# The order of the twenty-four matmuls of the tower's output product

**Trace summary.** One profiled execution on the slowest core, in us unless ns is written; L12 is line 12 of the kernel. 1 busy time (PEld: TensorE's weight loads), 2 busy tenths in 40 slices (PEclk: granted clock), 3 DMA queues, 4 the chain that ended last, 5 costly groups with the idle time before them and its releaser, 6 DMA issues. The chain is left out here.

```text
span 2505.9 us, 43979 instructions
## 1 busy us (share of the span) xinstructions
PE 2114.1 (84%) x13087; PEld 1666.7 (67%) x13087; DVE 1612.1 (64%) x4682; ACT 1338.5 (53%) x2662; POOL 730.1 (29%) x837
## 2 busy tenths in 40 slices
PE   3899999999999999868883685588988889888892
PEld 2788888888888888745562463355655556555782
DVE  4666666666666666356764675787877778676335
ACT  2445555555555544335554664587877778711330
POOL 5211111111111111032455565022222212256452
PEclk8999999999999999979986797699999899989896
DMA  6720010000000000023232433422222222152556
GB/s 110 179 35 5 7 34 1 8 11 27 1 8 3 1 1 0 11 81 59 44 61 55 120 98 128 145 81 79 77 73 59 57 78 83 27 149 103 162 168 240
DMA packets 212265, 167.47 MB, mean 67 GB/s; under 512 B 109185, under 2 KB 170161, under 8 KB 212081
## 3 DMA queue, kind: packets, MB, share of 16 engines
q1 hardware_dynamic: 192608, 121.80, 18.5%
q0 software_dynamic: 14240, 38.35, 4.9%
q10 hardware_dynamic: 5232, 5.14, 0.6%
HBM read 91.07 MB, written 74.14 MB: 66 GB/s over the span
## 5 line engine op out<-in xcount | busy, mean ns | idle before, releaser
L633 PE MATMUL psum_o<-w_s,hid_s 128*128 128x256 f32 x3072 | 384.1, 284 | 19.0 <-ACT hid L437 19.0
L619 PE MATMUL psum_h<-xn2T_s,w_s 128*128 128x512 f32 x1536 | 385.7, 401 | 7.0 <-ACT hid L437 3.7
L633 PEld LDWEIGHTS psum_o<-w_s,hid_s 128*128 128x128 f32 x3072 | 371.8, 188 | 26.9 <-issue 19.0
L436 ACT ACTIVATE hid_s<-psum_h,b 128x512 fp32r<-128x512 f32 x256 | 176.5, 690 | 338.9 <-PE psum_h L619 323.4
L619 PEld LDWEIGHTS psum_h<-xn2T_s,w_s 128*128 128x128 f32 x1536 | 283.3, 190 | 84.4 <-ACT hid L437 21.8
L2134 DVE CUSTOM_DVE_ANT_0 ra_z<-ra_psum_s,rhat 128x128 f32<-128x128 f32 (+3 forms) x512 | 228.6, 483 | 85.3 <-PE ra_psum_s L2249 70.8
L2084 ACT ACTIVATE ra_z<-ra_z,ra_nm 128x128 f32<-128x128 f32 (+3 forms) x512 | 244.7, 555 | 0.0
L2013 POOL TENSOR_SCALAR_AFFINE_SELECT ra_z<-ra_z 128x512 f32<-128x512 f32 x128 | 81.6, 637 | 446.8 <-DVE ra_z L2171 446.8
L2261 PE MATMUL ra_psum_p<-ident,ra_z 128*128 128x128 f32 x1280 | 182.7, 294 | 1.0 <-ACT turned L2076 1.0
L2249 PE MATMUL ra_psum_s<-ra_k_st,ra_q_st 48*128 48x128 f32 (+3 forms) x512 | 126.9, 366 | 63.4 <-DVE ra_mx L2134 47.2
L520 DVE TENSOR_TENSOR hid_s<-hid,hid_s 128x1024 fp32r<-128x1024 f32 x128 | 156.0, 1223 | 35.2 <-ACT hid L437 34.3
(11 more groups left out here) (394 smaller groups left out, 4284.0 us busy)
## 6 DMA issues: line engine op xcount, KB each, us to landing
ex_slots<-blank SPq DMA_DIRECT2D x1, 10296.0 KB, 33.9
ex_zT<-ex_slots SPq DMA_DIRECT2D x78, 132.0 KB
ex_rows<-ex_slots SPq DMA_DIRECT2D x8, 1056.0 KB, 9.8
w<-in_L_tok_w SPq DMA_DIRECT2D x8, 1024.0 KB, 6.4
ra_scratch<-ra_hi SPq DMA_DIRECT2D x32, 256.0 KB
ra_scratch<-ra_lo SPq DMA_DIRECT2D x32, 256.0 KB
ra_q_st<-ra_scratch SPq DMA_DIRECT2D x128, 64.0 KB
ra_k_st<-ra_scratch SPq DMA_DIRECT2D x128, 64.0 KB
```

Source lines behind the costliest of these rows:

```text
L436: act.activation(hid_s[:, 0, m, :], psum_h[:, m % 2, :], ACT.Gelu, bias=b1[:, m:m + 1])
L619: mm = pe.matmul(psum_h[:, m % 2, :], w1_s[:, w_part, k, m * P:(m + 1) * P], xn2T_s[:, x_part, k, :], start=(n == 0 and k == 0), stop=(n = ...
L633: mm = pe.matmul(psum_o[:, t // 2, (t % 2) * D:(t % 2 + 1) * D], hid_s[:, h_part, m, t * P:(t + 1) * P], w2_s[:, w_part, m, :], start=(n = ...
```

**Timings so far.**

- median of 3 runs: 2512.78 us (2505.85 to 2514.34)
- the profiled execution's own time: 2507.73 us
- span of the profile: 2505.9 us
- TensorE matmul busy, share of the span: 2114.1 us, 84%
- VectorE, ScalarE, GpSimd busy: 1612.1, 1338.5, 730.1 us
- output product (L633), 3,072 matmuls: 384.1 us busy
- TensorE clock granted over the execution: 0.916

**Reference program.**

```python
for l in range(L):
    x = x + ssm(layernorm(x, ln1_s[l], ln1_b[l]), A_diag[l], B[l], C[l], D[l])
    h = layernorm(x, ln2_s[l], ln2_b[l])
    h = jax.nn.gelu(jnp.einsum('btd,df->btf', h, w1[l]) + b1[l], approximate=False)
    x = x + jnp.einsum('btf,fd->btd', h, w2[l]) + b2[l]
return layernorm(x, lnf_s, lnf_b)
```

**Modification.**

`mlp_out` takes its 24 matmuls in another order. First come tiles 0 to 5 in the first two terms (12 matmuls), then tiles 6 and 7 in the same two terms (4), then the third term over all eight (8). For `t == 0` the product now starts when `hid_ready` has reached `FM * (j + 1)`, which is six tiles, and waits for all eight ahead of the matmul of tile 6. The wait for the low parts stays ahead of the third term. The other values of `t` take the same order without these waits. The matmuls themselves and their number are the same.

```diff
--- before.py
+++ after.py
@@ -622,16 +622,20 @@
 
             def mlp_out(j, t):
                 if t == 0:
-                    pe.wait_ge(hid_ready, 2 + FM * (j + 1))
+                    pe.wait_ge(hid_ready, FM * (j + 1))
                     pe.wait_ge(w2_split, (j >> 3) + 1)
                 if t % 2 == 0:
                     pe.wait_ge(o_added, 2 * j + t // 2 + 1)
-                for n, (h_part, w_part) in enumerate(TERMS):
-                    if t == 0 and n == 2:
+                early = [(n, m) for n in range(2) for m in range(FM - 2)]
+                late = [(n, m) for n in range(2) for m in range(FM - 2, FM)]
+                for at, (n, m) in enumerate(early + late + [(2, m) for m in range(FM)]):
+                    if t == 0 and (n, m) == late[0]:
+                        pe.wait_ge(hid_ready, 2 + FM * (j + 1))
+                    if t == 0 and (n, m) == (2, 0):
                         pe.wait_ge(hid_lo, FM // 2 * (j + 1))
-                    for m in range(FM):
-                        mm = pe.matmul(psum_o[:, t // 2, (t % 2) * D:(t % 2 + 1) * D], hid_s[:, h_part, m, t * P:(t + 1) * P],
-                                       w2_s[:, w_part, m, :], start=(n == 0 and m == 0), stop=(n == 2 and m == FM - 1))
+                    h_part, w_part = TERMS[n]
+                    mm = pe.matmul(psum_o[:, t // 2, (t % 2) * D:(t % 2 + 1) * D], hid_s[:, h_part, m, t * P:(t + 1) * P],
+                                   w2_s[:, w_part, m, :], start=(at == 0), stop=(at == 3 * FM - 1))
                 if t % 2:
                     mm.then_inc(o_done, 1)
```

**Estimate beforehand.** TensorE was taken to bound the tower. Removing 19.0 us of waits for the last Gelu tile, less 2 us returned at the low parts, gave 17 us off 2512.8 us: 2496 us, range 2488 to 2506 us.

**Outcome.** New time over old: 0.993, so faster.

| | before | after |
|---|---|---|
| median of 5 runs | 2512.78 us (2505.85 to 2515.05) | 2490.38 us (2486.45 to 2501.16) |
| ratio after to before | | 0.993, 95% interval 0.9904 to 0.9957 |
| the profiled execution's own time | 2507.73 us | 2501.16 us |
| span of the profile | 2505.9 us | 2499.4 us |
| first to last matmul of the output product | 973.8 us | 951.5 us |

The time fell by 22.4 us in the medians (0.9%). In a second comparison, with new runs of both kernels, it fell from 2519.99 to 2498.32 us, ratio 0.9912 (0.9897 to 0.9926). The forecast was 2496 us with a range of 2488 to 2506 us. The profiled execution of the changed kernel was the slowest of its five.

A forecast was written before the change was run, and what follows sets the result against it.

The forecast's parts named there:

- TensorE sets the tower's time, so its idle time is time of the tower: In the tower, TensorE was busy 193.6 and 196.6 us of two 200 us stretches, VectorE and ScalarE below 132 us.
- The first wait, for six tiles, is met on arrival: Before each step's output product: the last tile of `mlp_in` has already waited for those six tiles, so no wait remains.
- Twelve matmuls cover the rest of the wait: At the wait for tiles 6 and 7: twelve matmuls of 0.125 us last 1.5 us, the longest wait 1.4 us.
- The gain before deductions: TensorE's waits for the last Gelu tile before the output product: 32 times, 19.0 us in all, 0.59 us on average.
- 1 to 3 us would come back at the wait for the low parts: Before the third term: steps idle over about 0.85 us give back the excess, estimated 1 to 3 us over 32 steps.
- The sum, 17 us, and 2496 us: Whole kernel: 19.0 us gained less 2 us returned, 17 us or 0.7% off 2512.8 us, giving 2496 us.
- The way to be slower, a lower clock in the tower: Denser matmuls lower the tower's clock from 1.00 to 0.97, costing about 30 us, 2526 us; chance of slower 0.03.
- What follows the tower just starts earlier: Stages behind the tower start when it ends, so time saved in the tower is saved overall; no separate size given.

**Why the prediction was right.**

The main cause of the 22.4 us is that TensorE no longer stops before the output product while ScalarE finishes the last Gelu tile: with the new order kept and only that wait put back, the kernel took 2511.65 us (the kernel before 2511.79 us beside it) and its step 30.71 us, as before; without the wait the step is 29.97 us.

- **TensorE sets the tower's time, so its idle time is time of the tower.** Right. The 0.74 us that a step became shorter appear in the whole: 22.4 us less from the product's first matmul to its last (973.84 to 951.46 us), 22.4 us less in the medians.
- **The first wait, for six tiles, is met on arrival.** Right: the product's first matmul now follows the last transpose by 0.03 us, in each of the 30 steps in which transposes stand directly ahead of it. In the last two steps, where they do not, it follows the hidden tiles' last matmul by 0.23 us instead of 1.75 us.
- **Twelve matmuls cover the rest of the wait.** Right in those 30 steps, and more than was needed. With the old order and six matmuls ahead of the wait the tower was just as short (951.5 us, 2493.8 us in all); with three it won half (962.1 us, 2503.6 us). What counts is the work ahead of the wait, 0.12 us a matmul, up to the 0.80 us that there are to cover. In the last two steps twelve were 0.2 us too few. That cost nothing there, since the low parts came later still: with six ahead these steps were just as long.
- **The gain before deductions was put at 19.0 us, 0.59 us a step.** This term was too small: from start to start it is 26.7 us, 0.79 us in each of thirty steps and 1.52 us in each of the last two. It came from the idle time in the matmuls' rows (0.56 us in the step that was read). That idle time begins at the computed end of the transposes, 1.03 us after their start, while work that is ready starts after 0.79 us. Those 0.24 us a step were idle time which the row did not show. The weight loads' rows did show it: 0.79 us in the same step, 26.9 us in all.
- **1 to 3 us would come back at the wait for the low parts, in the few steps with a long idle time; the step that was read would have 0.32 us to spare.** The way was right, but the spare time was wrong and the amount too small. The product's first 48 matmuls became 0.07 us longer in each of thirty steps and 0.85 us in each of the last two, 3.7 us in all. With this wait put behind 16 more matmuls a usual step became 0.08 us shorter. Of the 0.32 us, 0.24 went because the product starts that much sooner than the computed end of the transposes, and 0.12 because the weights of the matmul that wants the low part load that much ahead of it; so the low parts come about 0.05 us late in a usual step. The waits view names 1.1 us of all this, in the last two steps.
- **The sum, 17 us, and 2496 us.** It comes to 26.7 - 3.7 = 23.0 us where 17 were forecast; 22.4 us were measured. The two errors pull in opposite directions and cancel in part. The measured 2490.38 us lies inside the range, towards its lower end, but the range had been drawn from the scatter of the runs and not for these errors, so that it holds the result is in part luck.
- **The way to be slower, a lower clock in the tower.** It did not occur: the granted clock was 0.99 and 1.00 in the two stretches from 400 to 800 us, as before, with TensorE busy for 196.5 and 200.0 us of 200. Only from 60 to 200 us was it lower, 0.94 against 0.96.
- **What follows the tower just starts earlier.** This went unquestioned, and is right only within some microseconds. In twelve profiles the untouched window attention stage took 331.9 to 338.1 us, longer where more of it ran at 1.2 GHz, and most of the difference arises in one stretch of 50 us where the clock does or does not come back to 2.4 GHz. The two pairs of profiles show 16 and 3 us more behind the shorter tower, the medians of the timed runs show nothing of it (22.4 and 21.7 us gained in all, 22.2 and 24.4 us of it in the tower). A pause that let the changed tower end where the old one had ended did not shorten that stage, and the same pause ahead of the old tower lengthened it. What moves the clock's changes stays open.

**What to carry to other kernels.**

When an engine that sets the time waits at the head of a long group for its last input, move the wait behind the work that does not need that input, and count how much is needed: here six matmuls of 0.12 us, in the old order, did what a new order of twenty-four did. Size a TensorE gap from start to start of the instructions around it and compare it with the same pair where nothing waits; the printed idle time of the matmuls was 0.56 us where 0.80 us could be had, and that of their weight loads, 0.79 us, was the better guide. When counting how much work covers a wait, count to the weight load that wants the data, here 0.12 us ahead of its matmul. Judge such a gain on the stage that it acts on (a step, or first to last matmul), since one profile's span, 6.5 us shorter here, can hide most of 22 us behind the variation of the stages that were not touched.

**What the runs showed of the hardware.**

- A stop of TensorE inside a run of equal matmuls is mostly missing from the idle column: with three matmuls ahead of the wait the 48 matmuls took 6.22 us from their start to the next transposes instead of 5.86 us. The timeline's row showed no idle time, and the page's group had 0.13 us a step.
- There was no fixed charge of 0.24 us for a stop: three matmuls of 0.12 us ahead of the wait shortened the step by 0.42 us.
- A wait that delays only a weight load shows as one wider distance between matmuls and as no idle time of theirs: where the low parts came about 0.05 us late, the second matmul behind the wait followed the first by 0.20 us instead of 0.12, and the step lost 0.08 us.
- The tower's usual step repeats to 0.02 us between two executions of a kernel, while the whole tower differed by 1.5 and 2.6 us (951.5 and 952.9 us; 973.8 and 976.4 us). The four later stages, with a clock that changes between its two levels, took 1446.5 to 1462.2 us in the profiles with the same instructions.
- In the window attention stage the same instructions took 2.8 to 3.8 us longer in the stretch between 240 and 290 us after the stage's start, according to whether the granted clock came back to 2.4 GHz at 277 us. Over the 27 us from 264 us on it was 0.64 to 0.70 in the three profiles where it did, and 0.50 to 0.57 in the nine where it did not.
